# A four-layer graph network: degree counts without opening and closing products, a third bank of early layer-1 products, loads in the order of use

## The edit

- The opening product (`cutw` x `ones`) and the closing `fix` product of each V bank and quarter go. The constant is in the bias of ScalarE's ReLU, so that now every ReLU has a bias; the degree row is put together by VectorE from the count's row 0 and the last tile's.
- Layer 0's sums move from banks Y[0] and Y[1] to Y[3] and half of `gates[0]`, so that layer 1's groups 0, 1 and 2 (before: 0 and 1) each have 24 of their products placed between the counting steps: 3, 17, 15 and 13 of them in quarters 1, 2, 3 and right after become 11, 23, 23 and 15.
- The pairs of a quarter are loaded in another order, and the idle products of quarter 0 are placed anew (11, 2 and 5 become 8, 13 and 3). The rows `x` are all loaded at the start, and the last 640 KB of them no longer wait for the fifth pair.
- The constants come in one transfer; `fix` and the identity are made on VectorE. On VectorE the sum of quad 4 stands behind `rows0`.
- In `layer1` the product list is rearranged for the three groups: 24 products (before: 32) stand between `combine(0, 7)` and `gate_sums`.

```diff
+        own = [Y[3][:, :], gates[0][:, 0:2, :].rearrange("p b d -> p (b d)")]
...
         ORDER = [
-            [15, 13, 14, 12, 9, 11, 8, 10, 5, 7, 4, 6, 3, 2, 1, 0],
-            [13, 12, 15, 14, 9, 8, 11, 10, 5, 4, 7, 6, 3, 2, 1, 0],
-            [13, 12, 15, 14, 9, 8, 11, 10, 5, 4, 7, 6, 3, 2, 1, 0],
-            [13, 12, 15, 14, 9, 8, 11, 10, 5, 4, 7, 6, 3, 2, 1, 0],
+            [15, 14, 13, 12, 11, 10, 9, 8, 5, 7, 6, 4, 3, 2, 1, 0],
+            [13, 12, 15, 14, 11, 10, 9, 8, 7, 6, 5, 4, 3, 2, 1, 0],
+            [13, 12, 15, 14, 11, 10, 9, 8, 7, 6, 5, 4, 3, 2, 1, 0],
+            [13, 12, 15, 14, 11, 10, 9, 8, 7, 6, 5, 4, 3, 2, 1, 0],
         ]
...
         def bank(layer, g):
-            return Y[(layer * G + g + 2) % 4] if layer else Y[g % 2]
+            return Y[(layer * G + g) % 4]
...
             for i, (lo, hi) in enumerate(X_PARTS):
-                if i == 2:
-                    sp.wait_ge(load[4], 16)
                 sp.dma_start(xrow[:, lo * B:hi * B, :], a["xrow"][:, lo * B:hi * B, :]).then_inc(x_in[i], 16)
             sp.dma_start(bias0, a["biases"][:, 0:D].to_broadcast([P, D])).then_inc(bias0_in, 16)
...
-            act.dma_start(consts[:, 0:P], a["consts"][:, 0:P]).then_inc(tri_in, 16)
-            act.dma_start(consts[:, P:3 * P + 2 * NM], a["consts"][:, P:3 * P + 2 * NM]).then_inc(consts_in, 16)
+            act.dma_start(consts[:, :], a["consts"]).then_inc(consts_in, 16)
...
                         else:
-                            nc.scalar.activation(wgt[:, c, tiles % 2, :], V[c][:, :], ACT.Relu,
-                                                 **({"bias": tile_bias[sums]} if sums else {})).then_inc(w_ready[c], 1)
+                            nc.scalar.activation(wgt[:, c, tiles % 2, :], V[c][:, :], ACT.Relu, bias=tile_bias[sums]).then_inc(w_ready[c], 1)
                     tiles += kind == "tile"
-                act.wait_ge(v_total[0], q + 1)
-                if q >= 1:
-                    act.wait_ge(row_out[0], 16 * q)
-                nc.scalar.activation(deg_row[0][0:1, :], V[0][0:1, :], ACT.Copy).then_inc(deg_picked[0], 1)
                 take_y(0, 2 * q)
...
             def pick_degree(q, c):
 
-                dve.wait_ge(v_total[c], q + 1)
+                dve.wait_ge(w_ready[c], (q + 1) * NS)
                 if q >= 1:
                     dve.wait_ge(row_out[c], 16 * q)
-                nc.vector.tensor_copy(deg_row[c][0:1, :], V[c][0:1, :]).then_inc(deg_picked[c], 1)
+                nc.vector.scalar_tensor_tensor(out=deg_row[c][0:1, :], in0=adj_tile(q, 0, c)[0:1, :], scalar=-float(KEEP + STEP),
...
+            summing = set()
+
+            def opens_sum(q, c):
+
+                if (q, c) in summing:
+                    return False
+                summing.add((q, c))
+                if q >= 1:
+                    pe.wait_ge(y0_out[c], q)
+                return True
+
             def weigh(q, jb, c):
 
-                if jb == JB - 1 and q >= 1:
-                    pe.wait_ge(y0_out[c], q)
+                first = opens_sum(q, c)
                 if q == 0 and jb % B == B - 1:
                     pe.wait_ge(s_ready, G - jb // B)
-                mm = nc.tensor.matmul(Y[c][:, :], S[0][:, jb, :], wgt[:, c, TILES.index(jb) % 2, :].bitcast(BF16),
-                                      start=(jb == JB - 1), stop=(jb == 0), skip_group_check=True)
+                mm = nc.tensor.matmul(own[c], S[0][:, jb, :], wgt[:, c, TILES.index(jb) % 2, :].bitcast(BF16),
+                                      start=first, stop=(jb == 0), skip_group_check=True)
...
             BETWEEN = (
-                {(2, 0): ((11,),), (5, 0): ((2,),), (6, 0): ((6, 3, 0), (6, 3, 1)), (6, 1): ((6, 2, 0), (6, 2, 1)), (7, 0): ((6, 1, 0), (6, 1, 1), (6, 0, 0), (6, 0, 1)), (12, 0): ((5,),), (13, 0): ((4, 3, 0), (4, 3, 1)), (13, 1): ((4, 2, 0), (4, 2, 1)), (14, 1): ((4, 1, 0), (4, 1, 1)), (15, 0): ((4, 0, 0), (4, 0, 1)), (17, 1): ((2, 3, 0), (2, 3, 1)), (18, 0): ((2, 2, 0), (2, 2, 1)), (18, 1): ((2, 1, 0), (2, 1, 1)), (19, 0): ((2, 0, 0), (2, 0, 1))},
-                {(10, 0): ((6, 3, 0), (6, 3, 1), (6, 2, 0), (6, 2, 1), (6, 1, 0), (6, 1, 1)), (11, 0): ((6, 0, 0), (6, 0, 1)), (14, 0): ((0, 0), (1, 0)), (15, 1): ((4, 3, 0), (4, 3, 1)), (16, 1): ((4, 2, 0), (4, 2, 1)), (17, 0): ((4, 1, 0), (4, 1, 1)), (17, 1): ((4, 0, 0), (4, 0, 1)), (20, 0): ((2, 3, 0), (2, 3, 1)), (20, 1): ((2, 2, 0), (2, 2, 1)), (21, 0): ((2, 1, 0), (2, 1, 1)), (21, 1): ((2, 0, 0), (2, 0, 1)), (23, 1): ((0, 1),)},
-                {(0, 0): ((1, 1),), (0, 1): ((0, 2),), (1, 0): ((1, 2), (0, 3), (1, 3), (0, 4)), (5, 1): ((1, 4),), (6, 0): ((0, 5),), (10, 0): ((6, 3, 0), (6, 3, 1), (1, 5), (0, 6), (1, 6), (6, 2, 0), (6, 2, 1), (0, 7), (1, 7), (6, 1, 0), (6, 1, 1)), (11, 0): ((6, 0, 0), (6, 0, 1)), (14, 0): ((0, 8), (1, 8), (0, 9)), (15, 1): ((4, 3, 0), (4, 3, 1)), (16, 1): ((4, 2, 0), (4, 2, 1)), (17, 0): ((4, 1, 0), (4, 1, 1)), (17, 1): ((4, 0, 0), (4, 0, 1)), (20, 0): ((2, 3, 0), (2, 3, 1)), (20, 1): ((2, 2, 0), (2, 2, 1)), (21, 0): ((2, 1, 0), (2, 1, 1)), (21, 1): ((2, 0, 0), (2, 0, 1)), (23, 1): ((1, 9),)},
-                {(0, 0): ((0, 10),), (0, 1): ((1, 10),), (1, 0): ((0, 11), (1, 11), (0, 12), (1, 12)), (5, 1): ((0, 13),), (6, 0): ((1, 13),), (10, 0): ((6, 3, 0), (6, 3, 1), (0, 14), (1, 14), (6, 2, 0), (6, 2, 1), (0, 15), (1, 15), (6, 1, 0), (6, 1, 1)), (11, 0): ((6, 0, 0), (6, 0, 1)), (14, 0): ((0, 16), (1, 16)), (15, 1): ((4, 3, 0), (4, 3, 1)), (16, 1): ((4, 2, 0), (4, 2, 1)), (17, 0): ((4, 1, 0), (4, 1, 1)), (17, 1): ((4, 0, 0), (4, 0, 1)), (20, 0): ((2, 3, 0), (2, 3, 1)), (20, 1): ((2, 2, 0), (2, 2, 1)), (21, 0): ((2, 1, 0), (2, 1, 1)), (21, 1): ((2, 0, 0), (2, 0, 1)), (23, 1): ((0, 17),)},
-                {(0, 0): ((1, 17), (0, 18), (1, 18), (0, 19), (1, 19), (0, 20), (1, 20), (0, 21), (1, 21), (0, 22), (1, 22), (0, 23), (1, 23))},
+                {(1, 0): ((8,),), (4, 0): ((13,),), (7, 0): ((6, 3, 0), (6, 3, 1)), (8, 0): ((6, 2, 0), (6, 2, 1)), (8, 1): ((6, 1, 0), (6, 1, 1)), (9, 0): ((6, 0, 0), (6, 0, 1)), (10, 0): ((3,),), (15, 1): ((4, 3, 0), (4, 3, 1)), (16, 1): ((4, 2, 0), (4, 2, 1)), (17, 0): ((4, 1, 0), (4, 1, 1)), (17, 1): ((4, 0, 0), (4, 0, 1)), (20, 0): ((2, 3, 0), (2, 3, 1)), (20, 1): ((2, 2, 0), (2, 2, 1)), (21, 0): ((2, 1, 0), (2, 1, 1)), (21, 1): ((2, 0, 0), (2, 0, 1))},
+                {(10, 1): ((6, 3, 0), (6, 3, 1)), (11, 1): ((6, 2, 0), (6, 2, 1)), (12, 1): ((6, 1, 0), (6, 1, 1)), (13, 0): ((6, 0, 0), (6, 0, 1)), (14, 0): ((0, 0), (1, 0), (0, 1), (1, 1), (0, 2), (1, 2), (0, 3), (1, 3), (0, 4)), (15, 1): ((4, 3, 0), (4, 3, 1)), (16, 1): ((4, 2, 0), (4, 2, 1)), (17, 0): ((4, 1, 0), (4, 1, 1)), (17, 1): ((4, 0, 0), (4, 0, 1)), (20, 0): ((2, 3, 0), (2, 3, 1)), (20, 1): ((2, 2, 0), (2, 2, 1)), (21, 0): ((2, 1, 0), (2, 1, 1)), (21, 1): ((2, 0, 0), (2, 0, 1)), (23, 1): ((1, 4), (0, 5))},
+                {(0, 1): ((1, 5), (0, 6)), (1, 0): ((1, 6), (0, 7), (1, 7), (2, 0)), (5, 1): ((2, 1),), (6, 0): ((2, 2),), (9, 0): ((2, 3), (2, 4)), (10, 1): ((6, 3, 0), (6, 3, 1)), (11, 1): ((6, 2, 0), (6, 2, 1)), (12, 0): ((6, 1, 0), (6, 1, 1)), (12, 1): ((6, 0, 0), (6, 0, 1)), (14, 0): ((2, 5), (2, 6), (2, 7), (0, 8), (1, 8), (2, 8), (0, 9), (1, 9), (2, 9), (0, 10), (1, 10)), (15, 1): ((4, 3, 0), (4, 3, 1)), (16, 1): ((4, 2, 0), (4, 2, 1)), (17, 0): ((4, 1, 0), (4, 1, 1)), (17, 1): ((4, 0, 0), (4, 0, 1)), (20, 0): ((2, 3, 0), (2, 3, 1)), (20, 1): ((2, 2, 0), (2, 2, 1)), (21, 0): ((2, 1, 0), (2, 1, 1)), (21, 1): ((2, 0, 0), (2, 0, 1)), (23, 1): ((2, 10), (0, 11))},
+                {(0, 1): ((1, 11), (2, 11)), (1, 0): ((0, 12), (1, 12), (2, 12), (0, 13)), (5, 1): ((1, 13),), (6, 0): ((2, 13),), (9, 0): ((0, 14), (1, 14), (2, 14)), (10, 1): ((6, 3, 0), (6, 3, 1)), (11, 1): ((6, 2, 0), (6, 2, 1)), (12, 0): ((6, 1, 0), (6, 1, 1)), (12, 1): ((6, 0, 0), (6, 0, 1)), (14, 0): ((0, 15), (1, 15), (2, 15), (0, 16), (1, 16), (2, 16), (0, 17), (1, 17), (2, 17), (0, 18)), (15, 1): ((4, 3, 0), (4, 3, 1)), (16, 1): ((4, 2, 0), (4, 2, 1)), (17, 0): ((4, 1, 0), (4, 1, 1)), (17, 1): ((4, 0, 0), (4, 0, 1)), (20, 0): ((2, 3, 0), (2, 3, 1)), (20, 1): ((2, 2, 0), (2, 2, 1)), (21, 0): ((2, 1, 0), (2, 1, 1)), (21, 1): ((2, 0, 0), (2, 0, 1)), (23, 1): ((1, 18), (2, 18))},
+                {(0, 0): ((0, 19), (1, 19), (2, 19), (0, 20), (1, 20), (2, 20), (0, 21), (1, 21), (2, 21), (0, 22), (1, 22), (2, 22), (0, 23), (1, 23), (2, 23))},
             )
...
                         slot(q, s, 0)
-                        if q == 0 and s == 0:
-                            pe.wait_ge(first_tile, 16)
-                        elif q == 0 and s == 1:
-                            pe.wait_ge(load[0], 16)
-                        elif kind == "tile" and at % 2 == 1:
+                        if kind == "tile":
                             i = landing(q, at // 2)
-                            pe.wait_ge(load[i % NLOAD], 16 * (i // NLOAD + 1))
+                            if i == 0 and at % 2 == 1:
+                                pe.wait_ge(first_tile, 16)
```

(94 more changed lines are left out.)

28 lines of the change are left out of this document (15 added, 13 removed).

## The program it belongs to

```python
def _L0_gnn_ref(input, adj, weight, bias):
    support = input @ weight
    mask = (adj != 0).astype(support.dtype)
    rank = jnp.cumsum(mask, axis=1)
    deg = rank[:, -1:]
    k = jnp.minimum(deg, float(MAX_NEIGH))
    pos = rank - (deg - k)
    w = mask * jnp.where(pos > 0, DECAY ** (k - pos), 0.0)
    return w @ support + bias

x = _layernorm(x + _L0_gnn_ref(x, adj, ...))
x = _layernorm(x + _L1_gnn_ref(x, adj, ...))   # two gated steps, each m = adj @ (x @ W), then a GRU-like gate
x = _layernorm(x + _L2_gnn_ref(x, adj, ...))   # D^-1/2 (A + I) D^-1/2 x W, D the degrees
x = _layernorm(x + _L3_gnn_ref(x, adj, ...))   # [x, (adj @ x) / (deg + 1)] W^T
```

## Where the time went without the edit

| | |
|---|---|
| time, median of 3 runs | 436.82 us (436.73 to 436.91) |
| the profiled execution | 436.67 us, span 434.6 us |
| TensorE busy | 411.6 us (95%), 2332 instructions |
| VectorE, ScalarE, GpSimd busy | 68%, 47%, 27% |
| ScalarE, a 128x512 weight ReLU with a bias (L396, x128) | 687 ns |
| the same without a bias (L396, x32) | 596 ns |
| mean granted TensorE clock | 0.991 |
| matrix loads | 107 to 109 GB/s until 165 us, 256 KB each |

### Profiler output for the unedited kernel

The page is one execution under the profiler, slowest core; times in us unless marked ns, Lnnn a source line. Parts: engine busy times, 40 slices in busy tenths (PEclk is TensorE's granted clock), DMA queues, the critical chain, the costliest instruction groups (busy, mean ns, idle before and its releaser), DMA issues.

```text
span 434.6 us, 6527 instructions
## 1 busy us (share of the span) xinstructions
PE 411.6 (95%) x2332; PEld 195.4 (45%) x2332; DVE 297.2 (68%) x855; ACT 205.7 (47%) x333; POOL 115.6 (27%) x154
## 2 busy tenths in 40 slices
PE   7678998999999999999999999999999999999991
PEld 2223332334334434445655555555544454454480
DVE  3468849758965997455954666886948757477773
ACT  3356787877787877417734443533322122112100
POOL 9211314211420100042221304334424434401111
PEclk9989999999999999999999999999999999999997
DMA  8999999999999992451110200000000101200000
GB/s 111 106 160 109 106 108 108 106 108 107 108 107 107 108 108 21 98 63 26 24 21 16 27 12 2 0 2 0 2 0 14 24 14 24 27 12 26 23 22 18
DMA packets 25103, 23.74 MB, mean 55 GB/s; under 512 B 14536, under 2 KB 16488, under 8 KB 25072
## 3 DMA queue, kind: packets, MB, share of 16 engines
q0 software_dynamic: 9360, 16.78, 38.6%
q1 hardware_dynamic: 15424, 6.36, 7.3%
q10 hardware_dynamic: 288, 0.20, 0.2%
HBM read 69.45 MB, written 1.06 MB: 162 GB/s over the span
## 4 chain that ended last, share of the span: by engine, by line
PE 74%; DMA 16%; DVE 3%; POOL 3%; issue 2%; ACT 0%; POOLq 0%
PE Y L1060 45%; DMA adjT<-in_adjT 16%; PE both L966 11%; PE Y L945 5%; PE Y L957 3%; PE both L927 2%; PE both L924 2%; PE both L973 2%; POOL adjT L311 1%; POOL rstd L283 1%; PE both L931 1%; PE both L918 1%; PE Y L1066 0%; DVE stat L505 0%; DVE work L509 0%
## 5 line engine op out<-in xcount | busy, mean ns | idle before, releaser
L1060 PE MATMUL Y<-adjT,S 128*128 128x512 fp8e4 (+1 forms) x1056 | 231.9, 373 | 0.1
L1060 PEld LDWEIGHTS Y<-adjT,S 128*128 128x128 f16 x1056 | 101.5, 98 | 109.3 <-POOL S L298 1.2
L396 ACT ACTIVATE wgt<-both,consts 128x512 int16<-128x512 f32 x128 | 85.4, 687 | 32.4 <-PE both L966 28.7
L283 POOL TENSOR_TENSOR rstd<-stat,mhalf 128x4 f32<-128x4 f32 (+2 forms) x29 | 36.1, 1245 | 157.7 <-DVE stat L511 157.7
L966 PE MATMUL both<-adjT,fix 128*128 128x512 fp8e4 x160 | 61.8, 386 | 7.1 <-DMA adjT<-in_adjT 6.1
L945 PE MATMUL Y<-wgt,S 128*128 128x512 bf16 x160 | 61.2, 383 | 0.0
L966 PE MATMUL both<-adjT,tri 128*128 128x512 fp8e4 x160 | 61.2, 382 | 0.0
L311 POOL DMA_DIRECT2D adjT<-in_adjT x63 | 35.6, 577 | 74.7 <-DMA adjT<-in_adjT 74.7
L531 DVE SCALAR_TENSOR_TENSOR work<-Y,yT 64x512 f32<-64x512 f32 x30 | 20.8, 694 | 50.7 <-ACT yT L355 50.3
L355 ACT ACTIVATE yT<-Y 64x512 f32<-64x512 f32 x30 | 17.6, 586 | 75.0 <-PE Y L1060 50.2
L966 PEld LDWEIGHTS both<-adjT,fix 128*128 128x128 bf16 x160 | 15.5, 97 | 50.6 <-ACT wgt L396 29.4
(11 more groups left out here) (120 smaller groups left out, 438.6 us busy)
## 6 DMA issues: line engine op xcount, KB each, us to landing
adjT<-in_adjT POOLq DMA_DIRECT2D x63, 256.0 KB, 39.0
out_rows<-xrow SPq DMA_DIRECT2D x7, 128.0 KB, 1.9
xrow<-in_xrow SPq DMA_DIRECT2D x1, 640.0 KB, 9.1
x<-in_w_gates SPq DMA_DIRECT2D x1, 512.0 KB, 5.4
biases<-in_biases SPq DMA_DIRECT2D x1, 384.0 KB, 4.2
x<-S SPq DMA_TRANSPOSE x24, 2.4
xrow<-in_xrow SPq DMA_DIRECT2D x1, 256.0 KB, 4.4
adjT<-in_adjT POOLq DMA_DIRECT2D x2, 128.0 KB, 6.1
```

The source lines that it names most:

```text
L283: nc.gpsimd.tensor_tensor(rstd[:, 0:blocks], stat[:, 2, 0:blocks], mhalf[:, 0:blocks], ALU.pow)\
L396: nc.scalar.activation(wgt[:, c, tiles % 2, :], V[c][:, :], ACT.Relu, **({"bias": tile_bias[sums]} if sums else {})).then_inc(w_ready[c], 1)
L1060: mm = nc.tensor.matmul(bank(layer, g)[:, 0:nb * P], S[layer % 2][:, jb, :], cols[:, jb, :], start=(jb == 0), stop=(jb == JB - 1), skip_gr ...
```

## Forecast, written ahead of the run

TensorE was taken to set the time almost throughout from about 40 us on, with loads holding it up only in quarter 0. 3.1 + 1.5 + 0.5 - 1.0 - 0.5 = 3.6 us off gave 433.2 us, range 430.8 to 435.9.

## Measured

Faster: a run takes 0.99% less time than it did.

| | before | changed kernel |
|---|---|---|
| time, median | 436.77 us (436.58 to 436.91, 4 runs) | 432.47 us (432.29 to 432.53, 4 runs) |
| span of the profiled execution | 434.6 us | 430.3 us |

The ratio is 0.9901, with a 95% interval of 0.9884 to 0.9918: 4.3 us faster. First the page of the changed kernel (busy time; then line, operation, count, busy us, mean ns, and idle time before with its releaser).

The account below looks back on a forecast made before the run.

Parts of the forecast that it names:

- 14 x 0.22 = 3.1 us: Sixteen wide products removed, the two opening ones of quarter 0 ahead of load waits; the other 14 save 3.1 us.
- Some 0.5 us: End of quarter 0 moves forward by only this much, since quad 2's sum needs the twelfth pair plus VectorE's sum.
- the slow case: Start, quarter 0: 640 KB of rows take about 6 us of the load stream; quarter 0 ends 5 us later, about 438.5 us.
- About 1.5 us of idle in quarter 1: Between quarter 1's and quarter 2's small products: idle that the eight added early products can fill, 1.5 us saved.
- The prediction's 40.4 us: Time from quarter 1's small products to quarter 2's before the change, 63.85 to 104.27 us, with 9 early products.
- About 1 us of idle: Behind quarter 3: 39 products cover the norm where 45 did, so about 1 us of idle appears.
- "0.5 us" for biases: First steps of each quarter: biases on ReLUs that had none (596 to 687 ns) widen gaps, costing 0.5 us.

## Afterwards

### Why the prediction was nearly right, and what each step of it was worth

The forecast was 433.2 us, 3.6 us less than before; measured were 432.47 us, 4.3 us less. A stage here is the time between two starts of the small products with which each quarter of layer 0 is closed (at 61.65, 101.66, 142.54 and 180.79 us in the changed kernel).

The main cause: TensorE sets the time, and it lost 4.3 us of work and waiting ahead of layer 1's last tiles: 2.2 us in quarter 0, 1.9 us by removed products and 1.2 us of idle time filled in quarter 1, less 1.1 us of new idle time behind quarter 3 (the rest is 0.1 us). The two largest parts are quarter 0's new schedule, that is its order of pairs, the rows at the start and the places of its idle and masked products (with it undone the kernel took 435.34 us, 2.9 more), and the removed products (with all sixteen put back 434.54 us, 2.1 more). What quarter 0 wins is kept only because the later quarters' loads were reordered too: with that order alone undone the kernel took 438.24 us (437.1 in the execution that was profiled), no faster than the 436.87 us of before beside it.

- **"14 x 0.22 = 3.1 us" for the removed products.** The mechanism was right, the size too large: 1.9 us in the profile, 2.1 by the medians. Ten products counted nearly in full (1.89 us), the four around the end of quarter 0 for nothing: with them put back, quarter 1's small products started at 61.67 us against 61.65. Around this border TensorE waits for ScalarE's last ReLU and for VectorE's copy of the degree row before it may overwrite the count, 1.02 us in three waits, and the four products (0.87 us) fit into them. A removed product counted here only where its engine did not wait next.
- **"Some 0.5 us" for quarter 0.** This is the term that was mis-sized most: 2.2 us measured between the kernels, and 2.56 with the schedule alone undone. The prediction took step 14, with quad 2's sum, as the limit and put it less than a microsecond earlier; its sum reached TensorE at 40.11 us, where step 14 of before ran from 42.62 us. The last wait for a load in the quarter ended at 33.63 us where it had ended at 38.94. The last 640 KB of rows at the start had no term in the sum, only the slow case; with them moved back alone the kernel took 433.78 us, 1.3 us more.
- **"About 1.5 us of idle in quarter 1", filled by added products.** The total was right (1.98 us less in this stage without the early products' own time, of which 0.78 are the removed products: 1.20 us of idle less), but not how. The idle time of before lay at step 10, 1.03 us at 75.64 us for pair 7, ahead of every early product. The new order of loads moved it to step 14, and there the added products fill it: with early products of two groups only, that wait shows as 1.06 us at 79.44 us. One part alone would not have done it. (The prediction's 40.4 us for this stage took its two ends from two views; in one view it is 40.25.)
- **"About 1 us of idle" behind quarter 3.** Right: 1.12 us by the stages, the largest piece of it 0.80 us ahead of the product at 189.28 us. With early products of only two groups, as before, it is gone, and the stage has 9.11 us as before. That is why the third group of early products (24 more products of layer 1 put between the counting steps) in all is worth just 0.7 us (0.5 in the profiled executions): with two groups the kernel took 433.18 us.
- **"0.5 us" for biases where there had been none.** The ReLUs did go from 597 to 687 ns. The four steps that open quarter 1 took 4.16 us from step 1's first product to the small products, where it was 3.97: 0.2 us. In the stage from quarter 2's small products to quarter 3's, with early products of two groups only and as many of them there as before (17), it took 39.73 us where it was 40.36: 0.63 us less, of which 0.77 are the removed products, so 0.14 us are left for the biases and all else. With the third group's products in the gaps not even that is left (0.78 us less without the products' own time). On their price the Trainium skill, "ScalarE: Activation LUTs", What ACT_TABLE_LOAD costs, says that each per-partition pointer operand adds about 93 ns to an ACTIVATE; this trace agrees, with 90 ns.
- **The slow case: rows ahead of the pairs cost 6 us of the load stream.** This did not happen, since the rows do not displace pairs byte for byte; a smaller loss did. The rates of the kernel before, per stretch of time (busy time of each engine, clock, DMA share, GB/s):

```profile
12.00:20.00 8.00, 5.16 (x23) 1.66 (x21) 3.55 (x5) 3.72 (x6) 1.64 (x3) 1.00 1.07 107
20.00:28.00 8.00, 4.55 (x19) 1.73 (x20) 6.07 (x12) 2.64 (x4) 1.21 (x3) 0.95 1.06 168
28.00:36.00 8.00, 7.79 (x29) 2.65 (x28) 5.63 (x17) 6.10 (x10) 1.73 (x4) 0.84 1.06 117
```

and of the changed kernel:

```profile
0.00:12.00 12.00, 7.71 (x20) 2.63 (x21) 4.06 (x18) 2.55 (x3) 9.96 (x22) 0.86 0.85 141
12.00:20.00 8.00, 7.94 (x36) 3.24 (x36) 2.07 (x4) 4.10 (x7) 1.59 (x3) 0.99 1.06 107
20.00:28.00 8.00, 7.79 (x35) 2.88 (x33) 5.84 (x8) 6.55 (x10) 1.60 (x3) 1.00 1.06 118
```

Pairs alone move at 107 GB/s; while the rows moved (20 to 28 us before) it was 168, so in those 8 us 0.49 MB came on top of the pairs' rate. The pairs did give way in part: their own queue moved 0.67 MB there, or 84 GB/s, beside 0.68 MB of the rows' queue, and at the start it moved 0.54 MB in the first 12 us, where with only the last rows back in the middle it was 0.72. So these rows cost the pairs 0.18 MB, 1.7 us of their stream, and not 6. The Trainium skill, "DMA: Bandwidth & Descriptors", SWDGE vs HWDGE vs iDMA, says that transfers issued by GpSimd and those issued by SyncE or ScalarE feed different queues inside each engine, which takes turns between them; the trace agrees with two streams that share, the pairs at 84 of the 168 GB/s. So in the changed kernel the rows were in by 12 us (141 GB/s), and the pairs had the stretch from 20 to 28 us nearly for themselves.

That the sum came out near the measured one was partly luck, since errors of opposite signs met: the gain was put 1.0 to 1.2 us too high for the removed products and 0.3 too high for the idle time filled, 1.7 to 2.1 too low for quarter 0, and the cost of the biases at least 0.3 too high. The total alone would have shown none of them.

### What to carry to other kernels

Where one engine sets the time but starts behind a stream of loads, read for each wait which load ends it, and ask of every change ahead of it whether that landing time moves: 2.2 us won in quarter 0 were lost again at one fixed landing (75.64 us before, 75.80 then) when the next quarter's order stayed. Work that may be moved forward filled a long wait here only where it stood ahead of it and behind the wait before, and what it leaves behind is missing as cover somewhere else; price both ends. And products removed next to a wait of their own engine were worth nothing (0.02 us for four), where the others were worth 0.19 us each; so count only those with work right behind them.

### What the runs showed of the hardware that was not expected

A second stream of loads got through beside a saturated one: 168 GB/s over 8 us, where the pairs alone had 107 before it and 107 or 108 from 36 us on, at the same DMA busy share (1.06 and 1.07). The pairs' own share of the 168 was 84 GB/s.

Waits of 2.50, 2.53, 2.61 and 2.87 us were followed by products of 0.61 us (at 27.60, 28.05 and 66.68 us at once, and at 36.13 us, 1.39 us after the wait's end), where behind waits of 2.09 and 1.80 us they kept 0.39 us. The length of the last wait alone does not tell them apart, though. With only the rows moved back, products kept 0.39 us behind a wait of 2.91 us, and with quarter 0's schedule undone they took 0.61 us behind one of 1.33 us:

```profile
29.98 0.39 PE L985 MATMUL both<-x,tri_sum 128*128 128x512 fp8e4 x1 [2.91 <-DVE x L584]
...
9.11 0.61 PE L978 MATMUL both<-adjT,fix 128*128 128x512 fp8e4 x1 [1.33 <-DMA adjT<-in_adjT]
```

In the kernel before, the clock granted in the stretch from 27 to 31 us was 0.57 of 2.4 GHz, so for most of it the lower level, 1.2 GHz. There the slow stretch cost nothing, since TensorE waited for a load once more, until 38.94 us. With the rows moved back, no load wait came after it; part of it fell into the wait for a sum of VectorE's (0.47 us in the changed kernel, none there), and it cost 0.58 us.
